# Delta-product attention with experts: loops of 24 iterations, decays formed for each token and spread by POOL, norms of the keys alone

**Profiler page.** How to read it: one execution, slowest core, us unless ns; L and a number is a source line. 1 busy time by engine, 2 the same in 40 slices (tenths; PEclk the granted TensorE clock), 3 DMA queues, 4 the chain that set the end, 5 groups by cost and what they waited for, 6 DMA issues and landing times. The chain is left out here.

```text
span 5268.9 us, 152499 instructions
## 1 busy us (share of the span) xinstructions
PE 4693.9 (89%) x50692; PEld 4103.3 (78%) x50692; DVE 3705.6 (70%) x9813; ACT 3669.7 (70%) x9026; POOL 1049.0 (20%) x975
## 2 busy tenths in 40 slices
PE   1899999999999999999999999999999976599993
PEld 0788888888888888888888888888888865488882
DVE  3787778778788788787787787787877742244446
ACT  2787877778787787778787777787777741155552
POOL 2112222222222222222222222221111101300004
PEclk6999999999999999999999999999999989799996
DMA  4222222222222222222222222222222213266664
GB/s 197 75 57 69 69 70 72 75 64 79 68 73 69 69 69 69 69 69 69 69 71 80 63 80 65 73 60 55 55 55 55 55 42 109 90 235 230 229 236 144
DMA packets 322339, 474.76 MB, mean 90 GB/s; under 512 B 85888, under 2 KB 267136, under 8 KB 302720
## 3 DMA queue, kind: packets, MB, share of 16 engines
q1 hardware_dynamic: 304784, 436.99, 28.5%
q0 software_dynamic: 6144, 16.79, 1.0%
q10 hardware_dynamic: 10608, 10.23, 0.6%
HBM read 351.96 MB, written 107.75 MB: 87 GB/s over the span
## 5 line engine op out<-in xcount | busy, mean ns | idle before, releaser
L1085 DVE SCALAR_TENSOR_TENSOR conv_acc<-bank,c_cur,conv_acc 128x256 f32<-128x256 f32 x2688 | 1283.0, 477 | 27.2 <-ACT conv_acc L898 4.6
L607 PE MATMUL bank<-x_cur,w_cur 128*128 128x259 f16 (+1 forms) x6144 | 855.2, 275 | 71.5 <-DMA g_cur<-g_parts 66.9
L955 ACT ACTIVATE inv<-bank 128x256 f16<-128x256 f32 x1536 | 608.2, 396 | 262.7 <-PE bank L702 241.2
L607 PEld LDWEIGHTS bank<-x_cur,w_cur 128*128 128x128 f16 (+1 forms) x6144 | 588.9, 102 | 138.8 <-DMA g_cur<-g_parts 67.8
L1141 DVE CAST_PREDICATED xs_lev<-mask,bank 128x256 f16<-128x256 uint16 x1536 | 657.5, 428 | 46.0 <-PE bank L691 4.2
L753 PE MATMUL bank<-state,kq_t 128*128 128x128 f32 x2048 | 482.7, 318 | 118.7 <-issue 84.9
L1246 POOL TENSOR_TENSOR squares<-kq_t 128x1024 f32<-128x1024 f32 x128 | 242.7, 1896 | 1689.9 <-ACT kq_t L910 1689.9
L1148 DVE SCALAR_TENSOR_TENSOR rhs<-bank,t_cur,v_rows 128x128 f32<-128x128 f32 x1024 | 352.3, 344 | 264.4 <-issue 151.2
L963 ACT ACTIVATE invt<-bank 128x256 f16<-128x256 f32 x1280 | 508.9, 398 | 23.0
L898 ACT ACTIVATE conv_acc<-bank,c_cur 128x256 f32<-128x256 f32 x896 | 423.6, 473 | 127.2 <-PE bank L607 126.9
L1154 DVE SCALAR_TENSOR_TENSOR state<-state,t_cur,bank 128x128 f32<-128x128 f32 x1024 | 351.9, 344 | 214.3 <-PE bank L775 210.7
(11 more groups left out here) (247 smaller groups left out, 11300.2 us busy)
## 6 DMA issues: line engine op xcount, KB each, us to landing
w_cur<-w_parts_scratch SPq DMA_DIRECT2D x128, 1024.0 KB, 6.8
ew<-e_parts_scratch SPq DMA_DIRECT2D x117, 896.0 KB, 6.1
x_cur<-x_parts_scratch SPq DMA_DIRECT2D x128, 259.0 KB, 7.1
x_slots<-no_rows SPq DMA_DIRECT2D x128, 256.0 KB, 6.4
e_parts_scratch<-e_pair SPq DMA_DIRECT2D x96, 224.0 KB, 2.8
y_scratch<-y_buf SPq DMA_DIRECT2D x128, 128.0 KB, 1.8
y_in<-y_scratch SPq DMA_DIRECT2D x32, 512.0 KB, 3.9
rows<-x_slots SPq DMA_DIRECT2D x39, 256.0 KB, 5.5
```

The costliest lines, as they stand in the source:

```text
L607: last = mm(bank[c % 2][:, 0:PW], w_cur[res][:, wp, k, c * P:(c + 1) * P].bitcast(BF16 if wp else F16), x_cur[res][:, xp, k, 0:PW].bitcast ...
L955: a(half(inv[g][:], l, 0), packed(halves(bank[4 + g]), l), ACT.Copy).then_inc(t_kept, 1)
L1085: v.scalar_tensor_tensor(acc, bank[c % 2][:, i:i + TB], c_cur[res][:, c, i:i + 1], acc, ALU.mult, ALU.add).then_inc(tap_step if i < TAPS - ...
```

**Starting point.**

- time, median of 3: 5299.64 us (5281.81 to 5305.36)
- the profiled execution: 5270.66 us, span 5268.9 us
- busy: PE 89%, PE weight load 78%, DVE 70%, ACT 70%, POOL 20%
- mean granted PE clock: 0.949 of full
- decay sums, L642 and L645, 128x512, 1000 to 3000 us: 124 of each, 443 ns
- decay exponential, L921, 128x512: 597 ns
- POOL squares, L1246, 128x1024: 1896 ns
- PE idle ahead of L753, "issue", 1000 to 3000 us: 44.3 us in 21 times
- DVE idle ahead of L1148, "issue", same stretch: 80.8 us in 13 times

**Computes.**

```python
def step(S, inp):                      # over t = 2048 tokens, for 2 x 8 heads
    qt, kt, vt, bt, gt = inp
    S = S * jnp.exp(gt)[..., None, None]
    for i in range(nh):                # nh = 3
        ki, vi, bi = (kt[:, :, i], vt[:, :, i], bt[:, :, i])
        kS = jnp.einsum('bhd,bhde->bhe', ki, S)
        S = S + bi[..., None, None] * (ki[..., None] * (vi - kS)[:, :, None, :])
    o = jnp.einsum('bhd,bhde->bhe', qt, S)
    return (S, o)
q = _l2norm(_short_conv(x @ Wq, conv_q)) * d ** (-0.5)     # reshaped to heads
k = _l2norm(_short_conv(x @ Wk, conv_k))
o = o * rsqrt(mean(o * o) + 1e-05) * rms_weight * silu(x @ Wg)
```

**Change tried.** PE, ACT and DVE peel eight bodies and loop over 24. The sums of decays are formed for each pair of tokens (128 rows x 32 columns for each chunk, all eight chunks in one bank) at the end of the body before; one exponential makes `decay_tok`, and POOL spreads it over the four groups of 32 columns and adds a 0/1 table for pairs of one token. The norms are formed for the 96 key rows of a chunk only.

```diff
-PEELED = 5
+PEELED = 8
+UNROLL = 24
...
-    neg = np.where(before, 0.0, MASKED).astype(np.float32)
+    neg = np.zeros((P, P), np.float32)
+    neg[:, 0:CH] = np.where((t[:, None] < np.arange(CH)[None, :]) & (j[:, None] < NH), 0.0, MASKED)
+    same = (before & (t[:, None] == t[None, :])).astype(np.float32)
...
-                rounds = (NIT - peeled) // RING
...
+                rounds = (NIT - peeled) // UNROLL
...
-                    for i in range(peeled, peeled + RING):
-                        turn = m + i // RING
-                        body(RING * turn + i % RING, turn, i % RING)
+                    for i in range(peeled, peeled + UNROLL):
+                        body(UNROLL * m + i, UNROLL // RING * m + i // RING, i % RING)
...  PE
-                                last = mm(bank[0][:, u:u + 1], squares[res][:, u].rearrange("p a b -> p (a b)"),
+                                last = mm(bank[0][0:96, u:u + 1], squares[res][:, u, 0:NH].rearrange("p a b -> p (a b)"),
                                           cst[:, C_ONES, 0:1], start=True, stop=True)
...  gram(1)
                                 at_least(pe, tt_kept, 2 * LV * nb)
+                                pe.wait_ge(decayed, nb + 1)
...
-                        @skip(sb_)
-                        def decays(g):
-                            if g == 0:
-                                pe.wait_ge(g_made, nb + 1)
-                            at_least(pe, fix_kept, 2 * nb - 1 + g)
-                            mm(bank[4 + g][:], laterb[0:96, :],
-                               g_upto[:, 4 * g:4 * g + 4, None, :].broadcast_to([96, 4, 4, CH]),
-                               start=True, stop=False)
-                            mm(bank[4 + g][:], identb[:], negmask[:, None, :].broadcast_to([P, 4, P]),
+                        @skip(sa)
+                        def decays():
+                            pe.wait_ge(g_made, n + 1)
+                            at_least(pe, tt_kept, 2 * LV * n)
+                            mm(bank[3][:, 0:TB], laterb[0:96, :], g_upto[:].rearrange("p a b -> p (a b)"), start=True, stop=False)
+                            mm(bank[3][:, 0:TB], identb[:], negmask[:, None, :].broadcast_to([P, UN, CH]),
                                start=False, stop=True).then_inc(decay_sum, 1)
...
                         from_state(0)
-                        decays(0)
                         gram(0)
-                        decays(1)
                         gram(1)
...
                         fix(1)
+                        decays()
                         norms()
...  ACT
-                            act.wait_ge(decay_sum, 2 * nb + g + 1)
-                            a(decay[g][:].rearrange("p a b -> p (a b)"), bank[4 + g][:], ACT.Exp).then_inc(decayed, 1)
+                            act.wait_ge(decay_sum, nb + 1)
+                            at_least(act, spread, 2 * nb)
+                            a(decay_tok[:].rearrange("p a b -> p (a b)"), bank[3][:, 0:TB], ACT.Exp).then_inc(decayed, 1)
...
                         nc.scalar.preload_act_table_set("natural_log_exp_and_others")
+                        exp_decay()
                         root_variance()
-                        exp_decay(0)
-                        exp_decay(1)
...  DVE
-                            dve.wait_ge(decayed, 2 * nb + g + 1)
+                            dve.wait_ge(spread, 2 * nb + g + 1)
...  POOL
+                        @skip(sb_)
+                        def spread_decay(g):
+                            pool.wait_ge(decayed, nb + 1)
+                            at_least(pool, n_made, UN * nb)
+                            tt(decay[:, 4 * g:4 * g + 4], decay_tok[:, 4 * g:4 * g + 4, None, :].broadcast_to([P, 4, 4, CH]),
+                               cst[:, C_SAME].rearrange("p (o a b) -> p o a b", o=1, a=4).broadcast_to([P, 4, 4, CH]), ALU.add)\
+                                .then_inc(spread, 1)
...
+                        spread_decay(0)
+                        spread_decay(1)
                         g_rows()
                         low(0)
```

More of the change, by code:

```diff
@@ L84, in constants @@
     row = np.concatenate([e * (B * T), (e[:, None] >= e[None, :]).reshape(-1), TS * np.arange(16), np.arange(NSLOT)])
-    c = np.concatenate([ident, neg, later_t, upto_t, ones, (p[:, None] < p[None, :]).astype(np.float32),
+    c = np.concatenate([ident, neg, later_t, upto_t, ones, same, (p[:, None] < p[None, :]).astype(np.float32),
                         np.broadcast_to(row.astype(np.float32), (P, row.size))], 1)
     return c, np.ascontiguousarray(masks.reshape(P, LEVELS * P))
-C_ID, C_NEG, C_LATER, C_UPTO, C_ONES = range(5)
+C_ID, C_NEG, C_LATER, C_UPTO, C_ONES, C_SAME = range(6)
 R_BEFORE, R_BASE, R_TRI, R_STEP, R_TILE, R_END = np.cumsum([0, P, E, E * E, 16, NSLOT]).tolist()
@@ L136, in build @@
         bank = [ctx.enter_context(nc.psum_tensor(f"bank{i}", [P, 512], F32)) for i in range(8)]
-        cst = sb("cst", [P, 5, P], F32)
+        cst = sb("cst", [P, 6, P], F32)
         tables = sb("tables", [P, NIT, 4, UN], F32)
@@ L146, in build @@
         identb = sb("identb", [P, P], BF16)
-        negmask = sb("negmask", [P, P], BF16)
+        negmask = sb("negmask", [P, CH], BF16)
         laterb = sb("laterb", [P, P], BF16)
@@ L189, in _ @@
                     sp.dma_start(wz_stage[:].rearrange("p a b -> p (a b)"), w_z).then_inc(z_in, 16)
-                    sp.dma_start(cst[:].rearrange("p a b -> p (a b)"), consts[:, 0:5 * P]).then_inc(consts_in, 16)
+                    sp.dma_start(cst[:].rearrange("p a b -> p (a b)"), consts[:, 0:6 * P]).then_inc(consts_in, 16)
                     sp.dma_start(mask_sb[:].rearrange("p a b -> p (a b)"), masks).then_inc(consts_in, 16)
@@ L292, in _ @@
                     v.tensor_copy(identb[:], cst[:, C_ID])
-                    v.tensor_copy(negmask[:], cst[:, C_NEG])
+                    v.tensor_copy(negmask[:], cst[:, C_NEG, 0:CH])
                     v.tensor_copy(laterb[:], cst[:, C_LATER])
@@ L393, in build @@
             g_upto = sb("g_upto", [96, UN, CH], BF16)
-            decay = [sb(f"decay{g}", [P, 4, P], F32) for g in range(2)]
+            decay_tok = sb("decay_tok", [P, UN, CH], F32)
+            decay = sb("decay", [P, UN, 4, CH], F32)
+            spread = sem("spread")
             n_t = [sb(f"n_t{g}", [P, 4, P], F32) for g in range(2)]
@@ L459, in run_bodies @@
                     body(n, n // RING, n % RING)
-                rounds = (NIT - peeled) // RING
-                assert peeled + rounds * RING == NIT
+                rounds = (NIT - peeled) // UNROLL
+                assert peeled + rounds * UNROLL == NIT and UNROLL % RING == 0
                 with eng.Fori(0, rounds) as m:
-                    for i in range(peeled, peeled + RING):
-                        turn = m + i // RING
-                        body(RING * turn + i % RING, turn, i % RING)
+                    for i in range(peeled, peeled + UNROLL):
+                        body(UNROLL * m + i, UNROLL // RING * m + i // RING, i % RING)
                 for n in range(NIT, NIT + STAGES - 1):
@@ L918, in exp_decay @@
                         @skip(sb_)
-                        def exp_decay(g):
-                            act.wait_ge(decay_sum, 2 * nb + g + 1)
-                            a(decay[g][:].rearrange("p a b -> p (a b)"), bank[4 + g][:], ACT.Exp).then_inc(decayed, 1)
+                        def exp_decay():
+                            act.wait_ge(decay_sum, nb + 1)
+                            at_least(act, spread, 2 * nb)
+                            a(decay_tok[:].rearrange("p a b -> p (a b)"), bank[3][:, 0:TB], ACT.Exp).then_inc(decayed, 1)
                         @skip(sb_)
@@ L1054, in _ @@
                     v.memset(state[:], 0.0)
+                    v.memset(k_sq[96:128], 1.0)
                     v.memset(eps_var[:], EPS_RMS * DH * EPS_K)
@@ L1092, in small @@
                             at_least(dve, ln_made, n)
-                            v.tensor_scalar(k_sq[:], bank[0][:, 0:UN], EPS_K, None, ALU.add).then_inc(k_sq_made, 1)
+                            v.tensor_scalar(k_sq[0:96], bank[0][0:96, 0:UN], EPS_K, None, ALU.add).then_inc(k_sq_made, 1)
                             dve.wait_ge(k_sq_made, n + 1)
@@ L1109, in system @@
                                 v.scalar_tensor_tensor(n_t[g][:, u], bank[2 + g][:, u * P:(u + 1) * P],
-                                                       c_n[:, 4 * g + u:4 * g + u + 1], decay[g][:, u],
+                                                       c_n[:, 4 * g + u:4 * g + u + 1],
+                                                       decay[:, 4 * g + u].rearrange("p a b -> p (a b)"),
                                                        ALU.mult, ALU.mult).then_inc(n_made, 1)
@@ L1238, in g_rows @@
                             pool.wait_ge(loaded[res], 64 * (turn + 1))
-                            at_least(pool, decay_sum, 2 * n)
+                            at_least(pool, decay_sum, n)
```

(4 more changed lines are left out.)

**Outcome.** Faster: a run takes 4.1% less time than it did.

The changed kernel takes 5080.31 us in the median of four runs (5078.27 to 5096.04), the kernel before 5302.5 us beside it (5281.81 to 5308.53): 0.9594 of its time, 95% interval 0.9561 to 0.9627, or 222 us less.

A forecast was written before the change was run, and what follows sets the result against it. The prediction took the attention part as bound by a nearly full PE, loop turns, and the ACT, POOL and DVE chain to the state. 5299.6 - 190 (turns) - 25 (decays) = 5085 us, range 5015 to 5160.

The forecast's parts named there:

- 36 turns at 5.3 us: Attention loops: 41 rounds of three become five of 24, removing nearly all the cost of 36 turns, 190 us.
- the period of twelve iterations: Attention part: twelve iterations take 386.6 us, 96.65 for three; 30.35 us without a turn, so a turn costs 5.6 us.
- straight code of 24 bodies: Attention loops: straight code inside a round shows no turn-like stall, so nearly all of that cost goes, 190 us.
- both PE's and DVE's stop: At a loop turn in attention: PE starts after 2.01 us of idle, DVE only after 5.16 us.
- PE's freed 0.65 us: Decays in each attention iteration: smaller products and a half-width exponential free about 0.65 us of PE, mostly becoming a wait.
- my term: Decays in attention: DVE gets through about 0.2 us earlier in each of 128 iterations, 25 us.
- the wrong chain: Attention body: what follows hangs on ACT's table load and exponential, POOL's spreading, then DVE's n_t and the state; 0.2 us gained.
- I price at nothing: Norms without queries in attention: they load 96 columns for 128, priced at no gain.
- The danger I named: POOL's spreading over 2 us per half delays DVE's n_t 1.7 us per iteration: 218 us, about 5305 us; slower 0.04.
- my 1.0 to 1.25: POOL's spreading of decays in attention: 1.0 to 1.25 us for each half, ready near 2055.5 and 2056.7.
- the rest: Attention gains besides fewer loop turns: decays 25 us, norms nothing.

**Why the prediction was right, and where it was not.**

The main cause is the number of turns. Before, PE, ACT and DVE turned back after every third iteration, and an iteration with a turn took 35.70 us where a plain one took 30.64; after, only four of 126 iterations have one (35.66 us). That is 181 of the 221 us by which these iterations became shorter. With the loops of 24 alone the kernel took 5141.65 us against 5306.96 beside it, 165 us less, with decays and norms as they were.

- **What a turn costs and how many go.** I had said 36 turns at 5.3 us, 190 us, from one turn and the period of twelve iterations. Measured: 36 fewer, 5.06 us each before, 181 us for all. The count was right and the price slightly high. I had found 30.35 us for an iteration without a turn, and so 5.6 us for a turn, where a plain one has a median of 30.69 us. The period was counted between two of DVE's normalizations that both stand behind a turn, the first 5.9 us after the reciprocal of its body and the last 4.5 us, so the 386.6 us were 1.5 us short; and the turn that I took off, 35.95 us, was longer than the mean of the four in them, 35.64. I took it that straight code of 24 bodies runs without such stops. The plain iteration stayed at a median of 30.69 us in it, so that held in the main. Yet PE stops a second time behind some of the turns that remain, and with the loops alone these four turns cost 8.4 us each in place of 5.
- **Why a turn costs that.** The prediction named both PE's and DVE's stop and did not part them. They lie side by side. With PE's loop alone lengthened the kernel took 5331.65 us, 30 more than 5301.96 beside it, as PE then stood for DVE (5.19 us in one turn) and its granted clock fell all the same, to 0.57 in the 4 us behind that; with DVE's alone 5279.06 us, 23 less. Lengthened together with ACT's they gave 165 us. In one turn PE's side is 2.0 us of standing and 2.6 us in which its opening matmuls run at a granted clock of 0.50, the 1.2 GHz level, in place of 1.00, or 2.4 GHz (5.70 us for what takes 3.10). ACT turned back just as often before and did not stand: between 300 and 4300 us no idle time of it has "issue" as its cause. With loops of 24 it stands 1.7 to 3.5 us at each of the four turns. Whether PE and DVE lengthened without ACT give the same 165 us was not tried.
- **The decays.** I had said that most of PE's freed 0.65 us would become a wait for the state behind table load, exponential, POOL's spreading and DVE's `n_t` (the products times their decays), with 0.2 us left, 25 us in all. The wait came: PE's second state product waits 0.82 us for the state, and table load to state is 5.46 us for 5.50. But a plain iteration takes 30.35 us with the long loops and the new decays, against 30.72 with the long loops alone: 0.37 us, nearly twice my term. I had followed the wrong chain. What sets the iteration runs beside the state: the first half of `n_t`, ACT's 16-bit copy of it (`n_high`), POOL's remainder (`n_low`), DVE's masked copy into `first`, and PE's next step, whose weight load waits for that copy in nearly every iteration, 0.28 us before and 0.22 after. Before, `n_high` stood in ACT's order behind `w_sol`, the copy of PE's first solution, and so behind PE's opening work. With less of that work it starts 0.43 us sooner (4.35 for 4.78 us from the table load), and then `n_t` limits it.
- **The norms.** "I price at nothing" was a step that failed. The 16 products of the norms take 1.44 us in place of 1.90, and with the long loops and the norms alone a plain iteration takes 30.27 us, 0.45 us less. They stand in PE's work ahead of the same `w_sol`, which comes 0.43 us sooner, and `n_high` with it. Once the decays have brought `w_sol` ahead of what `n_t` allows, the same 0.46 us of PE are worth 0.03 us (30.35 to 30.32). So nothing is the right price behind the decays, and the wrong one by itself; both together give 40 us in 126 iterations where I had 25.
- **POOL on the path.** The danger I named, spreading of over 2 us for each half, did not come: one takes 1.27 us, just above my 1.0 to 1.25. (The price that I gave for it, 218 us on 5085, comes to 5303 us, not 5305.) But POOL does sit on the path. Without the spreading, with the term for pairs of one token left out, the kernel took 5041.57 us and a plain iteration 30.01 us, so its two operations and what hangs on them cost 0.31 us of each iteration, about 39 us.

The sum was 5085 us and the time is 5080.31. The turns came out 9 us under their term and the rest 15 us over it, so the closeness of the sum owes something to two errors of opposite sign.

That a branch stops an engine is also a rule of the Trainium skill: the page "Runtime: NRT & Kernel Launch", section "Instruction fetch mechanics", says that instructions are fetched ahead only in straight order, and that "a taken branch whose target isn't in the current 2-page window forces a DMA fetch of the target page before execution can continue". By that rule a turn can stop an engine, and the length of straight code costs little. The traces agree for PE, with 2.1 us in the mean over 40 turns before, and for DVE, with 5.3 (3.0 to 9.5); a plain iteration has a median of 30.69 us with rounds of 3 and of 24. ACT, which did not stand at its turns of three iterations, shows that not every turn costs.

The traces also show the transfers. Part 3 of the page counts the transfers of instructions by queue, before and then with PE's loop alone lengthened:

```profile
q8 instruction: 510, 8.36, 0.7%
...
q8 instruction: 438, 7.18, 0.6%
```

The count is 510 in both kernels whose PE loop has three bodies and 437 or 438 in all six with 24: two transfers of 16 KB for each turn that goes. At each of the 40 turns before, PE begins again 1.7 to 2.1 us after such a transfer ends; in one of them it ends at 2018.33 us and PE begins at 2020.12. Between 1000 and 3000 us only 4% of all moments lie 1.7 to 2.1 us behind the end of one. That PE waits for these transfers is argued from their number and their times; no run changes them alone.

**What to carry to other kernels.**

Where several engines run loops beside each other, time an iteration with a turn against one without from any operation that occurs once in each; the difference times the turns that go is the gain. Where several engines stand side by side, lengthening one of them can give nothing: here PE's loop alone made the kernel 30 us slower and DVE's gave 23 us, of 165 with PE's, DVE's and ACT's. Two savings at the same spot need not add up: once one of them moves the path to another engine, price the second again on the new path. A small idle in front of the first of several merged instructions is no bound on what their producer costs, as the later ones can wait inside the merged time.

**What the runs showed that I had not expected.**

- With PE's loop alone lengthened, DVE's standing at its own turn grew from 5.3 to 6.2 us in the mean, and single turns made iterations of up to 41.8 us. In 4 us of one turn the DMA engines were 81% busy with 266 GB/s while PE, ACT and POOL stood. Whether DVE's turn is slowed by the transfers that run beside it was not tried and stays open.
- With the loops of 24 alone PE stopped a second time behind each of the four turns, for 4.34, 6.40, 2.23 and 1.17 us, with nothing to wait for. It did so too with the norms added and with PE's loop alone lengthened, but with the new decays only behind the first of the turns (2.79 us with the whole change). It is most of what those turns cost more (39.11 against 35.66 us in the mean), some 14 us of the time. In the trace of the loops alone PE begins again 1.5 to 1.7 us after a 16 KB transfer of instructions on q8 ends each time, as at a turn; why that transfer comes so late is open.
- DVE's copy of 128x256 from `mask_sb` and `n_high` takes 0.42 us at its shortest and 1.16 us at the change of bodies before, and it ends 0.3 us behind POOL's first `n_low` in each of six traces: before, with the loops alone, with loops and norms, with loops and decays, with the whole change, and with it but for the spreading. The kind of copy that reads a bank and a mask takes 0.43 us in the mean. The Trainium skill, page "SBUF — State Buffer", section "SBUF: two separate sides", says that a DVE operation with two inputs in SBUF and a GpSimd operation that reads SBUF take one pair of ports in turn, each for its whole length. The rows agree in that the copy ends behind POOL's operation wherever it began; that it ends 0.3 us behind it and takes 0.42 us by itself means that part of it overlaps. A run without `n_low` was not made.
